# First attention: the token-routing steps interleaved over more groups of heads, the first row maxima placed ahead of the choice of expert

## The chip, the cores and the metric

One core of one Trainium2 chip runs the whole kernel in one launch. The metric is the device time of a run in microseconds. The kernel before was timed in three runs, and one more execution was profiled; the durations in this document come from that profile unless a run is named.

## The reference, cut to what matters

The input is x of 16 x 256 tokens with 128 features. Layer 0 normalises x, runs a causal attention of 16 heads of 8 features with a relative position bias, and multiplies its result by the silu of a top-1 mixture of 8 experts. Layer 1 normalises again, runs a retention-like attention, and a top-2 mixture with a shared expert. The change touches only layer 0:

```python
logits = jnp.einsum('btd,de->bte', x, gate_W) + gate_b
top1 = jnp.argmax(logits, axis=-1).reshape(-1)      # the expert of each token: what the routing steps work out
...
attn = jnp.einsum('bhqd,bhkd->bhqk', q, k) / sqrt(d)     # masked, + bias
w = jax.nn.softmax(attn, axis=-1)                   # needs the row maxima
o = jnp.einsum('bhqk,bhkd->bhqd', w, v)
```

The expert mixture isn't computed with masks, as the reference has it. Each token is sent to a slot of its expert (a scatter in device memory), and the experts then work on tiles of slots. The routing steps turn 32 x 8 logits per partition into those slot numbers (`R.pos[0]`) and into the expert of each tile (`R.tile_expert`).

## The kernel before, in words

The code of layer 0 stands in `first_half`. Each engine has its own written-out order of work, and semaphores join them. Nothing reorders this at run time.

**Start.** x is loaded, measured, normalised and transposed in eight groups of four token tiles. TensorE (PE) also computes the router's logits into one PSUM bank (`p_misc`), and fills its idle time with dummy matmuls (`keep_warm`, L909). SyncE (SP) writes the projected queries and keys to device memory (`spill`) and reads them back rearranged (`stack`), batch by batch.

**Attention.** There are 16 batches of 16 heads, worked in 64 groups of four heads. `n` counts the groups and `x` the head in its group. In loop pass `(n, x)`, PE computes the scores of head x of group n+2 (`score`, L790 and L791) into one of three PSUM banks, then transposes head x of group n (`turn`, L803 to L805). At x = 3 it multiplies the probabilities of group n-1 with the values (`weigh`, L818 and L822). At fixed places it also projects a later batch and turns and projects a finished one (these use `p_misc` from pass (5, 2) on).

VectorE (DVE) makes the row maxima of head x of group n+2 in the same pass (`row_max`, L1140: a custom operation over 256 columns and one over 128, each with a read of its accumulator). PE may be at most three heads ahead of it, as `score` waits for the bank. GpSimd (POOL) subtracts the maxima of three heads of a group in two operations (`subtract_max`, L1436), and ScalarE (ACT) takes the exponent of the fourth head (`exponent`) and of the transposed others (`numerator`, L1048). At fixed passes DVE has further duties: `rest` (L1122), `third_part` (L1128), which SP's `spill` of batch b+2 waits for, `normalise` (L1147, L1150) and `residual` (L1157). They fall mostly in the third group of a batch.

**Routing, on DVE.** After the last logits (`read_logits`, L1218) DVE computes, ahead of every row maximum, the largest logit (`route_best`, L1223), which experts reach it (`route_hits`, L1226 and L1227), the first of them (`route_pick`, L1230 and L1231) and the mask (`route_mask`, L1234). Each waits for the one before it (`step`). PE's two ranking matmuls (`rank`) follow in pass (0, 1). Seventeen further steps (`route_step`, 0 to 16, `route_count` to `route_expert`, L1238 to L1308) follow at one per pass from n = 1, x = 0 to n = 5, x = 0; some are single operations and some are chains of up to four. `route_pos` is step 14, `route_expert` step 16.

**Scatter.** POOL issues 32 indirect DMAs (`scatter`, L506) once the positions are there, spread evenly over the groups n = SCATTER0 = 12 to 61. SP waits for the tile experts after it has issued the last `stack`, and for all 32 scatters before it loads the experts' first tokens.

The expert stage, layer 1's attention and its experts follow in order.

Of the kernel before, what the change touches and what calls it, by code (L numbers as in the profile page):

```python
# [10 lines left out]
ALU = mybir.AluOpType  # L11
ACT = mybir.ActivationFunctionType
X = mybir.AxisListType.X
# [35 lines left out]
KROWS = PARTS * PARTS * HD  # L49
QUAD = 4  # L50
EXP_FIRST = QUAD - 1
ROUTED = 1
WARM_FIRST, WARM_GROUP, WARM_LAST, WARM_MIDDLE = 10, 4, 4, 5
WEIGHED = 3
CLOSE_FROM = 3
SCATTER0 = 12
FILLED = 6
FILLS0, FILLS1 = (-(-(n * SLOTS + HALVES * P) // (P * FILLED)) for n in FULLS)
HALF = H // 2
# [450 lines left out]
def first_half(nc, R, D, f):  # L510
# [7 lines left out]
    with ExitStack() as ctx:  # L518
        sem, sem_m = Sems(nc, ctx), Sems(nc, ctx)

        def sb(name, shape, dt=F32):
            return ctx.enter_context(nc.sbuf_tensor(tag + name, shape, dt))
# [30 lines left out]
        best, first, pos_f = sb("best", [P, NT]), sb("first", [P, NT]), x_stats[:, :, 0]  # L553
        hit, mask_bf = sb("hit", [P, NT, E]), sb("mask_bf", [P, E, NT], BF16)
# [357 lines left out]
        @block.tensor  # L912
        def _(pe):
            pe.wait_ge(s["flags"], 3)
            keep_warm(pe, WARM_FIRST)
            pe.wait_ge(s["flags"], 6)
            turn_x(pe, 0)
            turn_x(pe, 1)
            project(pe, 0)
            values(pe, 0)  # L920
            for g in range(2, NG):
                turn_x(pe, g)
                if g == 4:
                    project(pe, 1)
                gate(pe, g - 2)
                keep_warm(pe, WARM_GROUP)
            project_bv(pe)
            gate(pe, NG - 2)
            keep_warm(pe, WARM_LAST)
            gate(pe, NG - 1)  # L930
            keep_warm(pe, WARM_LAST)
            for x in range(QUAD):
                score(pe, 0, x)
            project(pe, 2)
            for x in range(QUAD):
                score(pe, 1, x)
            for n in range(last):
                b, g = divmod(n, quads)
                for x in range(QUAD):
                    if n + 2 < last:  # L940
                        score(pe, n + 2, x)
                    turn(pe, n, x)
                    if n == 0 and x == 1:
                        rank(pe)
                    if n and x == WEIGHED:
                        weigh(pe, n - 1)
                    if (g, x) == (0, 2) and 0 < b < B - 2:
                        project(pe, b + 2)
                    if (g, x) == (1, 2) and b:
                        turn_o(pe, b - 1)  # L950
                    if (g, x) == (2, 2) and b:
                        turn_on(pe, b - 1)
                    if (g, x) == (3, 1) and b:
                        project_o(pe, b - 1)
                    if (g, x) == (3, 2) and b + 1 < B:
                        values(pe, b + 1)
            weigh(pe, last - 1)
            e_turn(pe, 0)
            e_turn(pe, 1)
            e_up(pe, 0)  # L960
            turn_o(pe, B - 1)
            e_tile(pe, 0)
            turn_on(pe, B - 1)
            e_tile(pe, 1)
            project_o(pe, B - 1)
            for i in range(2, e_tiles):
                e_tile(pe, i)
            tensor_m(pe)
            tensor_2(pe)
# [235 lines left out]
        per_tile = [P, NT, E]  # L1205
# [3 lines left out]
        def step(dve, ins):  # L1209

            done[0] += 1
            ins.then_inc(s["route"], 1)
            dve.wait_ge(s["route"], done[0])
# [7 lines left out]
        def route_best(dve):  # L1221
            dve.wait_ge(s["tables"], 10)
            step(dve, dve.tensor_reduce(best[:], R.logits[:], X, ALU.max))  # L1223

        def route_hits(dve):
            step(dve, dve.tensor_tensor(hit[:], R.logits[:], best[:].unsqueeze(2).to_broadcast(per_tile), ALU.is_equal))  # L1226
            step(dve, dve.tensor_tensor(hit[:], hit[:], em8, ALU.mult))  # L1227

        def route_pick(dve):
            step(dve, dve.tensor_reduce(first[:], hit[:], X, ALU.min))  # L1230
            step(dve, dve.tensor_tensor(R.pick[0][:], em8, first[:].unsqueeze(2).to_broadcast(per_tile), ALU.is_equal))  # L1231

        def route_mask(dve):
            dve.tensor_copy(mask_bf[:].rearrange("p e t -> p t e"), R.pick[0][:]).then_inc(s["mask_ok"], 1)  # L1234

        def route_count(dve):
            dve.wait_ge(s["ranked"], 1)
            dve.tensor_copy(count[:].rearrange("p e t -> p (e t)"), p_misc[:, E * NT:2 * E * NT]).then_inc(s["counted"], 1)  # L1238
            dve.wait_ge(s["counted"], 1)
# [68 lines left out]
            dve.tensor_scalar(R.tile_expert[0:1, 0:ROUTED0], owner[0][0:1, :], float(E - 1), None, ALU.min  # L1308
                              ).then_inc(s["owned"], 1)

        def route_step(dve, n):
            if n == 0:
                route_count(dve)
            elif n == 1:
                route_sum(dve)
            elif n == 2:
                route_rank(dve)
            elif n == 3:
                route_offset(dve)
            elif n == 4:  # L1320
                route_totals(dve)
            elif n == 5:
                route_tiles(dve)
            elif n == 6:
                route_halves(dve)
            elif n == 7:
                route_ends(dve)
            elif n == 8:
                route_starts(dve)
            elif n == 9:  # L1330
                route_beyond(dve)
            elif n == 10:
                route_shift(dve)
            elif n == 11:
                route_slots(dve)
            elif n == 12:
                route_slots_beyond(dve)
            elif n == 13:
                route_hit(dve)
            elif n == 14:  # L1340
                route_pos(dve)
            elif n == 15:
                route_owner(dve)
            elif n == 16:
                route_expert(dve)

        def e_bias(dve, i):
# [22 lines left out]
        @block.vector  # L1370
        def _(dve):
            dve.memset(R.zeros[:], 0.0)
            for g in range(NG):
                measure_x(dve, g)
                if g:
                    shift_x(dve, g - 1)
                if g == 1:
                    scale_w(dve)
                if g == 5:
                    rest(dve, 0, (0, 1))  # L1380
                if g == 6:
                    third_part(dve, 0)
                if g == 7:
                    rest(dve, 1, (0, 1))
            shift_x(dve, NG - 1)
            widen_bv(dve)
            third_part(dve, 1)
            add_bv(dve)
            read_logits(dve)
            route_best(dve)  # L1390
            route_hits(dve)
            route_pick(dve)
            route_mask(dve)
            for m in range(2):
                for x in range(QUAD):
                    row_max(dve, m, x)
            rest(dve, 2, (0, 1))
            for n in range(last):
                b, g = divmod(n, quads)
                for x in range(QUAD):  # L1400
                    if n + 2 < last:
                        row_max(dve, n + 2, x)
                    route_step(dve, QUAD * (n - ROUTED) + x)
                    if (g, x) in ((1, 3), (2, 1)) and 0 < b < B - 2:
                        rest(dve, b + 2, (g - 1,))
                    if (g, x) == (2, 0) and b:
                        normalise(dve, b - 1)
                    if (g, x) == (2, 3) and b + 2 < B:
                        third_part(dve, b + 2)
                    if (g, x) == (3, 2) and b:  # L1410
                        residual(dve, b - 1)
            e_bias(dve, 0)
            normalise(dve, B - 1)
            e_bias(dve, 1)
            e_result(dve, 0)
            e_bias(dve, 2)
            e_result(dve, 1)
            residual(dve, B - 1)
            for i in range(2, e_tiles):
                if i + 1 < e_tiles:  # L1420
                    e_bias(dve, i + 1)
                e_result(dve, i)
                g, at = divmod(i - CLOSE_FROM, 2)
                if 0 <= g < NG:
                    if at == 0:
                        measure(dve, g)
                    else:
                        close(dve, g)
            vector_m(dve)
            vector_2(dve)  # L1430
# [69 lines left out]
        def _(pool):  # L1500
# [46 lines left out]
            for n in range(last):  # L1547
# [5 lines left out]
                if fill_of(n) is not None:  # L1553
                    fill_ids(pool, fill_of(n))
                if n == SCATTER0:
                    for u in range(2):
                        pool.wait_ge(fill_sent[u], 16 * len(range(u, FILLS0, 2)))
                    pool.wait_ge(s["routed"], 1)
                at, steps = n - SCATTER0, last - 2 - SCATTER0
                if 0 <= at < steps:  # L1560
# [679 lines left out]
```

## Time and profile before

| what | value |
| --- | --- |
| three runs | 635.6, 638.77, 640.62 us; median 638.77 |
| profiled execution | 638.5 us, of which its span is 636.7 us |
| PE busy | 581.5 us (91%) |
| DVE busy | 451.2 us (71%) |
| ACT busy | 380.4 us (60%) |
| POOL busy | 420.1 us (66%) |
| mean granted TensorE clock | 0.963 |

Times in the rows count from the start of the span. In the chain of waits that ended last, PE holds 56% of the span and DVE 17%. The first attention runs from about 31 to 285 us.

### The profile page before, as it was taken

To read this page: it belongs to the slowest core of one execution; us is meant where nothing else is said; L and a number is where in the kernel's file an instruction comes from. 1 tells how busy PE (TensorE), PEld (TensorE's weight loads), DVE (VectorE), ACT (ScalarE), POOL (GpSimd) and SP (SyncE) were. 2 spreads that over 40 slices of the span, in tenths; PEclk is the share of its full clock that TensorE was granted. 3 is DMA by queue.
4 is the path that set the end of the run, shared out by engine and by line. 5 is a ranking of instruction groups with operands and counts; after the bars stand their busy time and mean duration, and the time that the engine had idled before them with its cause. 6 is when DMAs were issued, how large, how long until landed. Compare 5 with 4: busy or idle time off the path is not lost.

```text
span 636.7 us, 15136 instructions
## 1 busy us (share of the span) xinstructions
PE 581.5 (91%) x4724; PEld 475.8 (75%) x4724; DVE 451.2 (71%) x1896; ACT 380.4 (60%) x925; POOL 420.1 (66%) x481
## 2 busy tenths in 40 slices
PE   7987899999999999999988918999799799999996
PEld 4765677777777777769887805888689799999982
DVE  6489977777777777745798739488999544444477
ACT  6644787888888878775343428444688543333332
POOL 8464577787887778863767559003777777777750
PEclk8967999999999999999999967899999899999999
DMA  7634645545545445734777731000114658898476
GB/s 250 185 103 133 201 130 172 162 149 165 165 152 149 150 152 165 222 102 129 234 240 232 245 117 39 0 2 20 51 57 137 226 166 248 249 276 266 159 234 205
DMA packets 67998, 102.44 MB, mean 161 GB/s; under 512 B 9328, under 2 KB 45808, under 8 KB 67920
## 3 DMA queue, kind: packets, MB, share of 16 engines
q1 hardware_dynamic: 58016, 76.68, 41.2%
q0 software_dynamic: 7168, 16.40, 7.1%
q10 hardware_dynamic: 2736, 8.41, 3.3%
q8 instruction: 39, 0.64, 0.4%
q14 instruction: 39, 0.32, 0.2%
HBM read 68.27 MB, written 33.18 MB: 159 GB/s over the span
## 4 chain that ended last, share of the span: by engine, by line
PE 56%; DVE 17%; POOL 10%; DMA 6%; issue 6%; ACT 4%; SPq 1%; DVEq 0%; POOLq 0%; ACTq 0%
PE a_p_s L1749 7%; POOL slots L1665 7%; PE a_p_s L790 4%; PE a_p_o L818 4%; PE a_p_t L803 4%; PE a_p_t L805 3%; PE a_p_t L804 3%; DMA a_stacks<-parts 3%; PE a_p_misc L1761 3%; PE a_p_t L1749 2%; PE a_p_s L881 2%; PE a_p_qk L1761 2%; PE a_p_t L896 2%; PE a_p_o L822 2%; PE a_p_s L791 2%
## 5 line engine op out<-in xcount | busy, mean ns | idle before, releaser
L1665 POOL DMA_INDIRECT slots<-k_xn,k_pos x64 | 67.2, 1050 | 58.3 <-DVE k_pos L474 39.2
L1140 DVE CUSTOM_DVE_ANT_0 a_high<-a_p_s,f_shared 128x256 f32<-128x256 f32 x168 | 70.6, 420 | 31.8 <-PE a_p_s L791 31.4
L1436 POOL TENSOR_TENSOR a_high<-a_high,a_top 128x768 f32<-128x768 f32 x42 | 61.8, 1471 | 34.6 <-DVE a_top L1140 34.2
L1048 ACT ACTIVATE a_prob_more<-a_p_t 128x384 f32<-128x384 f32 x128 | 63.1, 495 | 30.2 <-PE a_p_t L805 28.3
L790 PE MATMUL a_p_s<-a_stacks 72*128 72x256 bf16 x256 | 72.3, 284 | 8.3 <-DVE a_top L1140 6.1
L1984 DVE TENSOR_TENSOR a_e_ws<-a_p_s,a_e_ws 128x512 f32<-128x512 f32 (+1 forms) x39 | 25.1, 643 | 53.2 <-ACT a_e_ws L1894 53.2
L1479 POOL DMA_INDIRECT tok<-a_fill,a_e_ids x39 | 39.0, 1001 | 31.6 <-DVE a_fill L1367 20.6
L791 PE MATMUL a_p_s<-a_stacks 72*128 72x128 bf16 x256 | 57.0, 223 | 0.0
L1749 PE MATMUL a_p_s<-a_fill,a_stacks 128*128 128x256 f32 (+1 forms) x236 | 53.3, 362 | 0.0
L1436 POOL TENSOR_TENSOR f_cos_sin<-f_cos_sin,a_top 128x768 f32<-128x768 f32 x22 | 32.3, 1469 | 28.9 <-DVE a_top L1140 28.7
L1672 POOL DMA_INDIRECT tok<-a_e_ws,a_e_ids x43 | 41.8, 973 | 13.1 <-issue 12.8
L983 ACT ACTIVATE f_shared<-f_shared 128x512 f32<-128x512 f32 (+1 forms) x46 | 25.2, 565 | 41.1 <-DVE f_shared L1354 40.9
L803 PE MATMUL a_p_t<-k_ident,a_low 128*128 128x128 f32 x168 | 48.2, 287 | 0.4 <-ACT f_w_sh L1048 0.3
L1140 DVE CUSTOM_DVE_ANT_0 f_cos_sin<-a_p_s,f_shared 128x256 f32<-128x256 f32 x88 | 37.2, 423 | 15.7 <-PE a_p_s L791 15.5
L1140 DVE CUSTOM_DVE_ANT_0 a_low<-a_p_s,f_shared 128x128 f32<-128x128 f32 x168 | 48.0, 286 | 0.0
L790 PEld LDWEIGHTS a_p_s<-a_stacks 72*128 72x128 bf16 x256 | 25.6, 100 | 30.0 <-DVE a_top L1140 20.3
L804 PE MATMUL a_p_t<-k_ident,a_high 128*128 128x128 f32 x168 | 46.3, 275 | 0.0
L805 PE MATMUL a_p_t<-k_ident,a_high 128*128 128x128 f32 x168 | 46.2, 275 | 0.0
L1140 DVE DVE_READ_ACCUMULATOR2_ANT a_top<- 128x1 f32 x512 | 42.5, 83 | 0.0
L1749 PEld LDWEIGHTS a_p_s<-a_fill,a_stacks 128*128 128x128 f32 x236 | 40.0, 192 | 3.4
L1048 ACT ACTIVATE f_w_sh<-a_p_t 128x384 f32<-128x384 f32 x64 | 31.3, 491 | 18.1 <-PE a_p_t L805 15.8
L818 PE MATMUL a_p_o<-a_prob_more,a_va 128*32 128x256 f32 x384 | 40.1, 386 | 0.0
(365 smaller groups left out, 1835.2 us busy)
## 6 DMA issues: line engine op xcount, KB each, us to landing
a_stacks<-parts SPq DMA_DIRECT2D x64, 288.0 KB
a_stacks<-in_W SPq DMA_DIRECT2D x39, 384.0 KB, 4.4
a_e_ws<-in_W SPq DMA_DIRECT2D x23, 514.0 KB, 3.5
slots<-a_fill ACTq DMA_DIRECT2D x19, 432.0 KB, 2.4
parts<-a_part SPq DMA_DIRECT2D x32, 192.0 KB, 2.4
a_stacks<-slots SPq DMA_DIRECT2D x29, 144.0 KB, 4.1
a_fill<-slots SPq DMA_DIRECT2D x19, 144.0 KB, 3.1
k_x<-in_x SPq DMA_DIRECT2D x8, 256.0 KB, 4.7
```

What stands on the lines that cost most here:

```text
L790: pe.matmul(p_s[n % banks][:, 0:S], q[:, P:S], k, start=True, stop=True)
L791: pe.matmul(p_s[n % banks][:, S:S + P], q[:, 0:P], k[:, 0:P], start=True, stop=True).then_inc(s["scored"], 1)
L803: pe.transpose(bank[:, 0:P], low[r][:, x, :], R.ident[:])
L804: pe.transpose(bank[:, P:S], high[r][:, x, 0:P], R.ident[:])
L805: pe.transpose(bank[:, S:S + P], high[r][:, x, P:S], R.ident[:]).then_inc(s["turned"], 1)
L818: return pe.matmul(p_o[32 * x:32 * (x + 1), S * i2:S * (i2 + 1)], va[b % 2][:, 0, i1, i2, x, :], prob[m % 2][x][:, 0:S], start=start, stop ...
L1048: act.activation(prob[m % 2][x], p_t[n % 2][:, 0:S + P], ACT.Exp, scale=-1.0).then_inc(s["prob_ok"], 1)
L1140: dve.tensor_tensor_reduce(out=out[:, x, :], in0=p_s[n % banks][:, cols], in1=bias_q[:, h, at], scale=-1.0, scalar=3.0e38, op0=ALU.add, op ...
L1436: pool.tensor_tensor(arg[:, 0:subtracted, :], arg[:, 0:subtracted, :], top[r][:, t, 0:subtracted].unsqueeze(2).to_broadcast([P, subtracted ...
L1665: pool.indirect_dma_start(D["slots1"], bass.IndirectOffsetOnAxis(ap=R.pos[n][:, t:t + 1], axis=0), R.xn[:, t, :], None).then_inc(done, 16)
L1672: pool.indirect_dma_start(D["tok1"], bass.IndirectOffsetOnAxis(ap=m.ids[r][:, k:k + 1], axis=0), y_out[r][:, k, :], None).then_inc(sent[r] ...
L1749: mm = pe.matmul(ph[u][c // 2][:, c % 2 * SLOTS:c % 2 * SLOTS + n], w[r][:, c * P:(c + 1) * P], x_t[u][:, 0:n], start=True, stop=True)
```

## The change

The row maxima of groups 0 and 1 now follow directly after the largest logit. The next operations (equality, hits, first, pick, mask) become steps of the interleaving. `route_step` is called in every pass from (0, 0) on, with h = 4n + x. Up to h = 18 it does one step at every second pass, from h = 20 on one at every third: is_best at h = 0, hits 2, first 4, pick 6, mask 8, nothing at 10 and 12, count 14, sum 16, rank 18, offset 20, totals 23, tiles 26, halves 29, ends 32, starts 35, beyond 38, shift 41, slots 44, slots_beyond 47, hit 50, pos 53, owner 56, expert 59. PE's ranking matmuls move from pass (0, 1) to (2, 3). The 32 scatters are spread over the groups 18 to 61. Every operation remains.

```diff
-ROUTED = 1
+ROUTE_RANK, ROUTE_EVERY = 10, 3
-SCATTER0 = 12
+SCATTER0 = 18
...
-                    if n == 0 and x == 1:
+                    if n == 2 and x == 3:
                         rank(pe)
...
+        def route_is_best(dve):
+            step(dve, dve.tensor_tensor(hit[:], R.logits[:], best[:].unsqueeze(2).to_broadcast(per_tile), ALU.is_equal))
+
         def route_hits(dve):
-            step(dve, dve.tensor_tensor(hit[:], R.logits[:], best[:].unsqueeze(2).to_broadcast(per_tile), ALU.is_equal))
             step(dve, dve.tensor_tensor(hit[:], hit[:], em8, ALU.mult))
 
+        def route_first(dve):
+            step(dve, dve.tensor_reduce(first[:], hit[:], X, ALU.min))
+
         def route_pick(dve):
-            step(dve, dve.tensor_reduce(first[:], hit[:], X, ALU.min))
             step(dve, dve.tensor_tensor(R.pick[0][:], em8, first[:].unsqueeze(2).to_broadcast(per_tile), ALU.is_equal))
...
-        def route_step(dve, n):
+        def route_step(dve, h):
+            if h < 2 * ROUTE_RANK:
+                n = h // 2 if h % 2 == 0 else -1
+            else:
+                n = ROUTE_RANK + (h - 2 * ROUTE_RANK) // ROUTE_EVERY if (h - 2 * ROUTE_RANK) % ROUTE_EVERY == 0 else -1
...
             route_best(dve)
-            route_hits(dve)
-            route_pick(dve)
-            route_mask(dve)
             for m in range(2):
                 for x in range(QUAD):
                     row_max(dve, m, x)
...
-                    route_step(dve, QUAD * (n - ROUTED) + x)
+                    route_step(dve, QUAD * n + x)
```

## Rows read from the trace of the kernel before

**Rows 1.** The page: clock in 40 slices of the span.
```profile
PEclk8967999999999999999999967899999899999999
```

**Rows 2.** Windows: stretch and length, busy time by engine (instructions), granted clock, DMA.
```profile
33.25:48.00 14.75, 13.49 (x87) 10.16 (x87) 12.66 (x71) 7.60 (x18) 9.81 (x11) 0.65 0.34 109
48.00:69.97 21.97, 16.45 (x154) 11.53 (x153) 21.11 (x94) 11.71 (x30) 10.11 (x13) 0.84 0.53 165
84.88:99.87 14.99, 14.93 (x164) 11.20 (x163) 11.74 (x71) 12.40 (x32) 10.26 (x11) 1.00 0.43 132
43.20:67.91 24.71, 19.18 (x173) 13.63 (x172) 23.71 (x101) 14.53 (x36) 12.11 (x16) 0.85 0.46 144
```

**Rows 3.** Windows: four successive groups of heads, and one late group.
```profile
84.88:88.82 3.94, 3.89 (x44) 2.77 (x43) 3.91 (x20) 3.57 (x10) 1.55 (x3) 1.00 0.19 77
88.82:92.25 3.43, 3.43 (x42) 2.83 (x41) 2.64 (x19) 2.73 (x8) 3.43 (x4) 1.00 0.47 141
92.25:96.20 3.95, 3.95 (x42) 2.91 (x41) 2.39 (x16) 2.65 (x6) 3.40 (x4) 1.00 0.41 127
96.20:99.87 3.67, 3.67 (x42) 2.69 (x41) 2.81 (x18) 3.45 (x9) 1.88 (x3) 1.00 0.69 188
257.95:261.04 3.09, 3.08 (x38) 2.23 (x37) 2.31 (x17) 2.53 (x6) 2.89 (x4) 1.00 0.29 96
```

**Rows 4.** Timeline of DVE at the start: start us, us, engine line op.
```profile
30.62 0.42 DVE L1223 TENSOR_REDUCE a_best<-k_logits 128x32 f32<-128x256 f32 x1
...
33.25 0.62 DVE L1140 CUSTOM_DVE_ANT_0 f_cos_sin<-a_p_s,f_shared 128x256 f32<-128x256 f32 x1
...
39.16 0.88 DVE L1122 SCALAR_TENSOR_TENSOR a_p_qk<-a_p_qk,k_b_qk,a_part 128x256 f32<-128x256 f32 x2
```

**Rows 5.** Timeline of PE: in brackets the idle time before, and who ended it.
```profile
34.14 0.40 PE L790 MATMUL a_p_s<-a_stacks 72*128 72x256 bf16 x1 [2.65 <-DVE a_top L1140]
```

**Rows 6.** Windows: two stretches at the lower clock.
```profile
34.14:38.55 4.41, 4.05 (x17) 2.55 (x17) 3.23 (x23) 1.55 (x4) 2.85 (x3) 0.50 0.68 189
...
54.30:61.10 6.80, 5.34 (x35) 3.86 (x36) 6.46 (x30) 2.28 (x7) 2.74 (x4) 0.50 0.50 161
```

**Rows 7.** Timeline of DVE: row maxima back to back, and two routing steps.
```profile
34.01 0.42 DVE L1140 CUSTOM_DVE_ANT_0 f_cos_sin<-a_p_s,f_shared 128x256 f32<-128x256 f32 x1
...
34.56 0.42 DVE L1140 CUSTOM_DVE_ANT_0 f_cos_sin<-a_p_s,f_shared 128x256 f32<-128x256 f32 x1
...
43.76 0.42 DVE L1238 COPY a_counted<-a_p_misc 128x256 f32<-128x256 f32 x1
...
58.56 0.42 DVE L1285 TENSOR_TENSOR a_counted<-a_counted,a_shift_by 128x256 f32<-128x256 f32 x1
```

**Rows 8.** Timeline of DVE: five long routing operations, and L1261, of L1265's shape.
```profile
47.07 0.90 DVE L1251 TENSOR_TENSOR a_counted<-a_counted 128x256 f32<-128x256 f32 x1
...
50.16 0.17 DVE L1261 TENSOR_SCALAR a_rows<-a_tiles 128x8 f32<-128x8 f32 x1
...
51.12 1.47 DVE L1265 TENSOR_SCALAR a_rows<-a_tiles 128x8 f32<-128x8 f32 x1
...
53.42 1.17 DVE L1269 TENSOR_TENSOR a_gap<-k_caps,a_ends 128x2 f32<-128x2 f32 x1
...
59.58 1.01 DVE L1288 TENSOR_TENSOR a_counted<-a_counted,a_start 128x256 f32<-128x256 f32 x1
...
63.86 1.23 DVE L1298 CAST k_pos<-a_x_stats 128x32 int32<-128x32 f32 x1
```

**Rows 9.** Timeline of POOL: a smaller and a larger one of its subtractions.
```profile
43.29 0.83 POOL L1436 TENSOR_TENSOR a_low<-a_low,a_top 128x384 f32<-128x384 f32 x1
...
51.09 1.47 POOL L1436 TENSOR_TENSOR a_high<-a_high,a_top 128x768 f32<-128x768 f32 x1 [2.34 <-DVE a_top L1140]
```

**Rows 10.** Waits of PE, 80 to 280 us: us in total, times, longest.
```profile
PE a_p_s L790 <- DMA a_stacks<-parts: 1.6, 3, 0.8
```

**Rows 11.** Groups of instructions on POOL, 85 to 280 us: busy, mean ns, idle before.
```profile
L506 POOL DMA_INDIRECT slots<-k_xn,k_pos x31 | 30.8, 994 | 5.0 <-issue 4.9
```

More of the change, by code:

```diff
@@ L1309, in route_expert @@
                               ).then_inc(s["owned"], 1)
-        def route_step(dve, n):
-            if n == 0:
+        def route_step(dve, h):
[3 more added lines that the diff above has]
+                n = ROUTE_RANK + (h - 2 * ROUTE_RANK) // ROUTE_EVERY if (h - 2 * ROUTE_RANK) % ROUTE_EVERY == 0 else -1
+            if n == 0:
+                route_is_best(dve)
+            elif n == 1:
+                route_hits(dve)
+            elif n == 2:
+                route_first(dve)
+            elif n == 3:
+                route_pick(dve)
+            elif n == 4:
+                route_mask(dve)
+            elif n == 7:
                 route_count(dve)
-            elif n == 1:
+            elif n == 8:
                 route_sum(dve)
-            elif n == 2:
+            elif n == 9:
                 route_rank(dve)
-            elif n == 3:
+            elif n == ROUTE_RANK:
                 route_offset(dve)
-            elif n == 4:
+            elif n == ROUTE_RANK + 1:
                 route_totals(dve)
-            elif n == 5:
+            elif n == ROUTE_RANK + 2:
                 route_tiles(dve)
-            elif n == 6:
+            elif n == ROUTE_RANK + 3:
                 route_halves(dve)
-            elif n == 7:
+            elif n == ROUTE_RANK + 4:
                 route_ends(dve)
-            elif n == 8:
+            elif n == ROUTE_RANK + 5:
                 route_starts(dve)
-            elif n == 9:
+            elif n == ROUTE_RANK + 6:
                 route_beyond(dve)
-            elif n == 10:
+            elif n == ROUTE_RANK + 7:
                 route_shift(dve)
-            elif n == 11:
+            elif n == ROUTE_RANK + 8:
                 route_slots(dve)
-            elif n == 12:
+            elif n == ROUTE_RANK + 9:
                 route_slots_beyond(dve)
-            elif n == 13:
+            elif n == ROUTE_RANK + 10:
                 route_hit(dve)
-            elif n == 14:
+            elif n == ROUTE_RANK + 11:
                 route_pos(dve)
-            elif n == 15:
+            elif n == ROUTE_RANK + 12:
                 route_owner(dve)
-            elif n == 16:
+            elif n == ROUTE_RANK + 13:
                 route_expert(dve)
```

## The prediction

> **What bounds the kernel now.** I read the page first. The clock line has its first dip at the start of the attention [rows 1]. The windows then split the attention into batches of four groups of heads. From 70 us on the batches are alike. In the one from 84.88 to 99.87 PE is busy 14.93 of 14.99 us at the full clock and DVE 11.74, so PE sets the pace and DVE has some 3.2 us to spare. The two batches ahead of that are different: 14.75 us at a clock of 0.65 with PE busy 13.49, and 21.97 us in which DVE is busy 21.11 and PE only 16.45 [rows 2]. There DVE is the bound, and the routing steps are what it has there and not later.
>
> Group by group the steady batch takes 3.94, 3.43, 3.95 and 3.67 us. DVE fills 3.91 us of the first (third_part, normalise and one rest fall in it) but only 2.64, 2.39 and 2.81 of the others [rows 3]. So the room for routing steps is uneven: none in every fourth group.
>
> **Part 1, the head start.** The row maxima begin at 33.25 us. The largest logit starts at 30.62 and takes 0.42 [rows 4], 0.03 more for its semaphore. The scores are there by then, so the maxima begin at about 31.07: **2.2 us** earlier. These five operations are not saved but come back in passes 0 to 8.
>
> **Part 2, batches 0 and 1.** They last from 33.25 to 69.97, that is 36.7 us [rows 2]. After the change:
> - Groups 0 and 1: eight row maxima at 34.56 - 34.01 = 0.55 us [rows 7], 4.4 us, and rest at 0.88 [rows 4]: 31.1 to 36.4.
> - Groups 2 and 3: 2.2 us of maxima, two steps of 0.45 (0.42 [rows 7] and the semaphore) and 0.1 for a wait: 3.2 us each, DVE-bound. To 42.8. PE at the full clock needs no more (3.09 for a plain group [rows 3]).
> - Group 4: 2.2, the mask at 0.7, third_part 0.6, 0.5 of wait: 4.0. Group 5 has one step; PE's 3.5 rules (3.43 in rows 3). Group 6: PE's 3.95. Group 7: PE's 3.67.
> - Together 42.8 + 15.1 = 57.9 against 69.97: **12.0 us** earlier, part 1 included.
>
> In this sum stands the clock. PE idled 2.65 us until the first maximum [rows 5], and the clock granted next, from 34.14 to 38.55, was half [rows 6]; it was half again from 54.30 to 61.10 [rows 6], after a stretch in which DVE held PE up. After the change the first hole is about 0.5 us long and the second isn't there, so I take the upper level, 2.4 GHz, throughout. If the first dip stays, batch 0 takes its 14.75 us again and not 42.8 - 31.1 = 11.7: 3.0 us lost.
>
> **Part 3, what is given back later.** From tiles to expert, twelve steps move into groups that are PE-bound now. The stretch 43.20 to 67.91, 24.7 us, held all seventeen old steps [rows 2]; 17 maxima at 0.55 and one third_part take 10.0, the steps 14.7. Of this 4.4 us is waiting: the five long operations took 0.90, 1.47, 1.17, 1.01 and 1.23 where their forms need 0.42, 0.17, 0.17, 0.42 and 0.17 [rows 7, 8]. L1265 started 0.03 us after a subtraction of POOL's and ended with it [rows 8, 9]. So 10.3 us is work, 2.5 of it in the first five steps, and **7.8 us** in the twelve.
>
> They fall in groups 8 to 16, two steady batches and one first group. Spare there: 2 x 3.2 us [rows 2]. PE feels DVE's lag only beyond about 1.8 us, as it is three heads of 0.93 us ahead. So work alone, 7.8 - 6.4 = 1.4, would cost nothing. What counts is how long steps wait for POOL, which is busy with the two subtractions, 1.47 + 0.83 = 2.3 us, of each 3.7 [rows 9], from just behind the third maximum. By place: a step at x = 2 starts ahead of POOL (free, but a chain can be caught by its last operation, as L1265 was, 1.1 us); at x = 3 it waits some 0.9; at x = 0 some 0.65; at x = 1 some 0.3. Three, three and three of the twelve stand at x = 3, 0 and 1, and one chain at x = 2: 2.7 + 2.0 + 0.9 + 1.1 = 6.7 us at most, none at least. In the trace of before, the same twelve waited 1.30 + 1.00 + 0.59 + 1.06 = 3.95. I take 4, the nearest. Since spare time isn't where it is wanted (owner and expert, with all duties, fall into group 16), I count all of the 4 and another 0.5 as lost: **4.5 us**.
>
> The Trainium skill (SBUF — State Buffer, "Who interferes with whom") states that a VectorE operation with two SBUF inputs, and one in a two-port mode, is blocked for the whole of a GpSimd operation that started first, while a reduce or one with a single SBUF input isn't. The trace agrees: L1238, which reads PSUM, took 0.42 from 43.76 on, with POOL subtracting from 43.29 to 44.12 [rows 7, 9]; the five long ones are of the blocked kinds.
>
> **Moves costed at nothing.** The ranking matmuls stand in PE's queue at (2, 3), 0.4 us for both ahead of a weigh. The mask is made at (2, 0) and the count asked for at (3, 2), so none waits. Their bank is wanted by others from (5, 2), the rank step is at (4, 2). The positions come at (13, 1), POOL wants them at group 18. SP wants the tile experts after its last stack. All of these are covered by five passes and more, except that mask to ranking has three: without that cover PE would stand for up to 0.5 us once. POOL issues 32 scatters of 0.99 us [rows 11] over 44 groups in place of 50: 2.3 + 0.73 x 0.99 = 3.0 us of a group's 3.7. Its last one stays in group 61, so the end of the attention is as it was, and what follows shifts as one.
>
> **Sum.** 12.0 - 4.5 = 7.5 us earlier. The profiled execution took 638.5 us, 0.3 under the median of 638.77, so 638.5 - 7.5 = **631.0 us**. The ends: no waiting, 12.0 earlier, 626.5; every wait at its full price, 12.0 - 6.7 = 5.3 earlier, 633.2; that and the first dip, 636.2.
>
> **The rivals.**
> - *Forecast*, half of the waits, 628 to 632.4: 45%.
> - *Hidden waits*: PE's lead swallows all; 12.0 earlier, 626.5. For it: PE is busy 3.89 of 3.94 us in the very group in which DVE has no room [rows 3], so a lag of DVE's is swallowed today. Against: DVE spares only 0.03 us there, and three of the twelve steps fall into groups of that kind. 15%.
> - *Every step waits for POOL*, the skill's rule at its full weight in this denser interleaving, 6.7 us by the places above: 633.2. 18%.
> - *The early clock dip stays* on top of the forecast: 631.0 + 3.0 = 634.0. For it: the 4.05 us of PE's work in the 4.41 behind the hole were at half clock [rows 6]; at the full one it has gaps again, since DVE leads there. 8%.
> - *DVE was never the wall*: the stacks of batch 2 or ACT held batch 1, the steps merely filled their time, and just the head start stays: 638.5 - 2.2 = 636.3. Against: DVE busy 21.11 of 21.97. 9%.
> - *Slower*: the stacks of queries and keys come too late. PE waited for them three times, 0.8 us at the longest [rows 10]. Scatter traffic is denser, and every fill is packed into a shorter stretch. Were all 15 later batches to begin with such a wait, 15 x 0.8 - 1.6 = 10.4 us are lost: 631.0 + 10.4 = 641.4. It decides from (7.5 + 1.6) / 15 = 0.6 us per batch. Against: three hits in 15 under almost that traffic. 5%.
>
> **Numbers.** The range from 626 to 635.6 takes in the first four and leaves out most of the last two. One per cent, about what a measurement of this kernel can tell from no change, is 632.4 or less for faster and 645.2 or more for slower. Faster: forecast and hidden waits, 0.60. Within: 0.18 + 0.08 + 0.09 + the slower case's 0.03 below 645.2, 0.38. Slower by over 1%: its other 0.02.
>
> **What would show it.** In the new trace: the first L1140 near 31.1 and PE's idle time before its fourth score under 1 us; no half clock between 33 and 61; the maxima of group 4 begin near 43 (48.00 now), of group 8 near 58 (69.97 now), of group 12 near 75 (84.88 now). Part 3 is right if batches 2 and 3 grow from 14.9 to about 16 to 17 us each with PE waiting for L1140, and steps at x = 3 and x = 0 show 0.8 to 1.3 us where 0.42 is needed. The prediction is wrong if group 8 starts after 62, if batches 2 and 3 stay at 14.9 (then more is won), if PE waits for stacks in most batches, or if time after the attention moves by itself.

## The result and the profile after

The changed kernel took 634.56 us in the median of 14 runs (632.13 to 640.11), the kernel before 640.36 in 14 runs taken with them (635.52 to 644.82). The ratio is **0.9927, 95% interval 0.9903 to 0.9951**: 4.7 us less (3.1 to 6.2), where 7.5 us were forecast. The quotient of the two medians, 0.9909, lies inside the interval. The profiled execution took 636.19 us, its span 634.5.

Single executions scatter by several us outside the attention, and by up to 3 us inside it (shown with the scatters below), so I count from the start of `route_best` (L1223), whose code and everything ahead of it are unchanged. It started at 30.62 us before [rows 4] and at 35.26 here. The program ahead of it is the same, and of the 14 profiles of this study eleven have it between 30.6 and 31.4, one at 33.5 and two at 35.2. So the changed kernel's profile began its attention 4.6 us late by chance. Counting from the first row maximum of group 63 to the end, the study's profiles differ by up to 6 us as well (357.4 to 363.1), in code that they don't change; the kernel below that leaves steps out, and so works on other rows there, took 363.3.

The windows of the changed kernel show batches 0 to 4 (columns as in rows 2):

```profile
36.00:47.71 11.71, 9.34 (x82) 6.21 (x80) 11.57 (x69) 6.95 (x17) 9.16 (x10) 1.00 0.30 88
47.71:62.81 15.10, 14.99 (x163) 10.85 (x162) 14.27 (x75) 12.28 (x32) 12.59 (x15) 1.00 0.66 219
62.81:80.52 17.71, 14.55 (x156) 10.40 (x156) 17.19 (x85) 12.13 (x30) 8.64 (x10) 1.00 0.50 166
80.52:95.76 15.24, 15.16 (x164) 11.07 (x163) 14.97 (x77) 12.23 (x31) 10.71 (x11) 1.00 0.52 154
95.76:114.36 18.60, 15.23 (x164) 11.22 (x163) 15.30 (x76) 12.73 (x32) 10.52 (x12) 1.00 0.40 116
```

The first two lines answer to 14.75 and 21.97 us [rows 2]: 11.71 and 15.10, at the full clock. From `route_best` to group 8 it is 27.55 us against 39.35, **11.8 us less**. Then come 17.71, 15.24 and 18.60, 51.55 together, where before the three took 44.83: **6.7 us given back**. I call this stretch **groups 8 to 20**: from the first row maximum of group 8 to that of group 20. Before, it was this line, with PE busy almost throughout:

```profile
69.97:114.80 44.83, 44.11 (x483) 33.06 (x481) 35.34 (x212) 36.69 (x93) 32.64 (x34) 1.00 0.52 159
```

In the first and the last batch of it PE is now busy only 14.55 and 15.23 us. The rest of the attention, to group 63, took 162.2 us against 160.7: 1.5 us more. 11.8 - 6.7 - 1.5 = 3.6 us are gained by this profile from `route_best` to group 63.

At the front, on PE, the first hole is 0.56 us long (2.65 in rows 5), and the next projections run at the full clock:

```profile
36.70 0.28 PE L790 MATMUL a_p_s<-a_stacks 72*128 72x256 bf16 x1 [0.56 <-DVE a_top L1140]
36.82 0.22 PE L791 MATMUL a_p_s<-a_stacks 72*128 72x128 bf16 x1
36.88 0.65 PE L766 MATMUL a_p_qk<-k_xt,k_w_qkv 128*128 128x256 f32 x2
```

In groups 8 to 20 routing operations answer to rows 8, with the same forms. On DVE's timeline:

```profile
66.23 1.02 DVE L1265 TENSOR_SCALAR a_rows<-a_tiles 128x8 f32<-128x8 f32 x1
...
75.05 1.10 DVE L1280 TENSOR_TENSOR a_start<-a_ends,a_rows 128x16 f32<-128x16 f32 x1
76.18 0.74 DVE L1281 TENSOR_TENSOR a_shift_by<-a_start,a_ends 128x8 f32<-128x8 f32 x1
76.96 0.17 DVE L1282 TENSOR_TENSOR a_start<-a_start,a_upto 128x7 f32<-128x7 f32 x1
...
100.86 1.11 DVE L1310 TENSOR_SCALAR a_owner<-a_owner 128x23 f32<-128x23 f32 x1
102.00 0.76 DVE L1311 TENSOR_TENSOR a_owner<-a_owner 128x23 f32<-128x23 f32 x1
```

and on POOL's:

```profile
74.65 1.47 POOL L1451 TENSOR_TENSOR a_high<-a_high,a_top 128x768 f32<-128x768 f32 x1 [1.72 <-DVE a_top L1140]
76.08 0.83 POOL L1451 TENSOR_TENSOR a_low<-a_low,a_top 128x384 f32<-128x384 f32 x1
```

Forms that need 0.17 us take 0.74 to 1.11, all but L1282. L1280 ends at 76.15 and L1281 at 76.92, as POOL's larger and smaller subtraction do (76.12 and 76.91): one chain of four is caught by both. I call **step waits** the sum, over the 25 operations of the twelve steps from tiles to expert, of what each took beyond the shortest time of its form. It is 6.2 us here and 4.1 before.

What PE waited for from 62 to 115 us (us in total, times, longest):

```profile
PE a_p_misc L849 <- DVE a_o_n L1150: 2.8, 2, 1.8
PE a_p_s L790 <- DVE a_top L1140: 1.7, 2, 1.2
PE a_p_s L790 <- DMA a_stacks<-parts: 1.2, 2, 0.7
PE a_p_qk L779 <- DVE a_part L1128: 0.9, 1, 0.9
```

Before, the same batches held one such wait, 0.6 us for `normalise`. Only 1.7 us of the 6.6 is for a row maximum, and 1.2 is for stacks. Most is for `normalise` (a_o_n) and `third_part` (a_part), duties in front of which a routing step stands in DVE's queue. Ahead of the two late `normalise` stood these, which need 0.17 and 0.53 us:

```profile
61.45 0.92 DVE L1259 TENSOR_TENSOR a_total<-a_upto 128x7 f32<-128x7 f32 x1
...
96.33 1.14 DVE L1305 TENSOR_TENSOR a_counted<-k_tile_row,a_ends 128x368 f32<-128x368 f32 x1
```

The first is of `totals`, a step ahead of the twelve, and isn't in the 6.2 us.

### The profile page after: what moved, and what is told of

The parts are those of the page before. It is cut to its first block, busy times and chain, and to the rows that moved or that the text cites. A ratio compares the mean times of both kernels' runs of the same rounds, so it can differ in the third digit from the quotient of the medians.

```text
span 634.5 us, 15141 instructions
## 1 busy us (share of the span) xinstructions
PE 580.1 (91%) x4724; PEld 473.0 (75%) x4724; DVE 452.2 (71%) x1896; ACT 381.4 (60%) x925; POOL 422.8 (67%) x481
## 4 chain that ended last, share of the span: by engine, by line
PE 51%; DVE 19%; POOL 13%; DMA 8%; issue 6%; ACT 2%; SPq 1%; DVEq 0%; POOLq 0%
POOL slots L1680 7%; PE a_p_s L1764 7%; DMA a_stacks<-parts 4%; PE a_p_o L818 3%; PE a_p_s L790 3%; PE a_p_t L803 3%; POOL tok L1494 3%; PE a_p_t L805 2%; PE a_p_t L804 2%; PE a_p_t L1764 2%; PE a_p_misc L1776 2%; PE a_p_qk L1776 2%; PE a_p_s L881 2%; DVE a_high L1140 2%; PE a_p_o L822 2%
## 5 line engine op out<-in xcount | busy, mean ns | idle before, releaser
L790 PE MATMUL a_p_s<-a_stacks 72*128 72x256 bf16 x256 | 70.5, 277 | 8.0 <-DMA a_stacks<-parts 4.2
L791 PE MATMUL a_p_s<-a_stacks 72*128 72x128 bf16 x256 | 55.6, 218 | 0.0
```

Of the source, the lines that this page charges most:

```text
L790: pe.matmul(p_s[n % banks][:, 0:S], q[:, P:S], k, start=True, stop=True)
L791: pe.matmul(p_s[n % banks][:, S:S + P], q[:, 0:P], k[:, 0:P], start=True, stop=True).then_inc(s["scored"], 1)
```

## The experiments

The theory after the result: the spreading, not the head start alone, took away the wall of batches 0 and 1; what was given back is routing steps held while POOL works, in passes where it subtracts. The rivals: the mere work of the steps in groups without room; the denser scatters. Twelve kernels were run, four to a chip session, each session with its own runs of the kernel before.

### Each half of the change alone

Head start alone (dense steps, scatters as before):

```diff
-            if h < 2 * ROUTE_RANK:
-                n = h // 2 if h % 2 == 0 else -1
-            else:
-                n = ROUTE_RANK + (h - 2 * ROUTE_RANK) // ROUTE_EVERY if ...
+            n = h if h < 5 else h - 1 if h >= 8 else -1
...
-                    if n == 2 and x == 3:
+                    if n == 1 and x == 3:
                         rank(pe)
```

> Head start alone: the first row maxima follow the largest logit as in the changed kernel, but the routing steps stay dense, one per pass from pass (0,0) to (6,0), and the scatters start at group 12 as before. Theory (the spreading carries the gain, the wall of groups 2 to 7 is VectorE's sum of work): VectorE has the same work in one unbroken stretch and saves only its few idle times at the start, so 0 to 2 us faster than before, and group 12 starts at most 2 us earlier, counted from the largest logit. Rival (the hole in TensorE's work and the half clock behind it were what cost): most of the changed kernel's gain, 4 us or more, is here already.

Ratio 1.0016 (0.9977 to 1.0055). Its batches 0 and 1:

```profile
31.68:45.78 14.10, 10.57 (x79) 6.50 (x78) 12.68 (x72) 6.71 (x16) 10.93 (x11) 0.88 0.36 116
45.78:69.20 23.42, 16.48 (x168) 11.02 (x166) 22.49 (x95) 14.16 (x35) 11.69 (x15) 1.00 0.51 159
```

DVE is busy 22.49 of 23.42 us: part of the five steps that left the front is paid in the wall. Group 8 came 38.25 us after `route_best`, 39.35 before, so 1.1 us of the head start was left. Group 12 came 55.9 us after it, 54.3 before. The loss is in the batch between: PE waited there for `normalise`, 0.6 us before, and now

```profile
PE a_p_misc L849 <- DVE a_o_n L1150: 2.8, 1, 2.8
```

as the last step, `expert`, stands directly ahead of that `normalise` here. By the runs the head start alone is worth nothing; that it was slower to group 12, and not a little faster, was not expected.

Spreading alone (the five operations ahead of the first maximum, as before):

```diff
-                    if n == 2 and x == 3:
+                    if n == 0 and x == 1:
                         rank(pe)
...
-            if n == 0:
-                route_is_best(dve)
...
+            if n < 5:
+                pass
...
             route_best(dve)
+            route_is_best(dve)
+            route_hits(dve)
+            route_first(dve)
+            route_pick(dve)
+            route_mask(dve)
```

> Spreading alone: the choice of expert and the mask stay ahead of the first row maximum as before, the other steps stand at the changed kernel's passes, scatters from group 18. Theory: the first hole of 2.65 us and the half clock behind it stay, so batch 0 takes 14 to 15 us; batch 1 takes about 15 as in the changed kernel; against before 1 to 4 us faster. Rival (the head start carries it): no gain.

Ratio 0.9965 (0.9932 to 0.9997), 2.2 us less, within the 1 to 4 expected. Batch 0 took 12.42 us, not the expected 14 to 15; the half clock stayed, but shorter (mean clock 0.73 against 0.65 in rows 2), and four of the changed kernel's steps aren't in this batch. Batch 1 took 15.45. It gives back even more than the changed kernel: 52.3 us for groups 8 to 20, of which 1.6 are PE's waits for stacks (1.2 there), step waits 6.3.

### Work or waiting: only the pass changes

Four kernels put the steps from offset on at every fourth pass, all behind the same head of the group. Among the four, work and density are equal; only the place against POOL's subtractions differs. (The changed kernel has a step at every third pass.)

```diff
-                n = ROUTE_RANK + (h - 2 * ROUTE_RANK) // ROUTE_EVERY if (h - 2 * ROUTE_RANK) % ROUTE_EVERY == 0 else -1
+                n = ROUTE_RANK + (h - 2 * ROUTE_RANK) // QUAD if h % QUAD == 1 else -1
```

with 1, 3, 2 and 0 as the last number.

> The changed kernel, with its steps from offset on placed at every fourth pass, always behind the second head's maximum (x = 1), where the subtractions of GpSimd are over at TensorE's pace. Theory (what was given back after group 8 is steps waiting for GpSimd, 6.2 us in the changed kernel's trace): the twelve steps from tiles to expert wait under 2 us together, groups 8 to 20 take 3 to 5 us less than in the changed kernel, and the whole is 8 to 10 us faster than before. Rival (it is their mere work in groups without room, or their semaphores): no different from the changed kernel and from the kernel with x = 3, about 5 us faster than before.

> As the kernel with x = 1, the same steps at every fourth pass, but always behind the fourth head's maximum (x = 3), just where GpSimd has begun its larger subtraction. Same work, same density. Theory of the waits: 8 to 12 us of waiting in the twelve steps, groups 8 to 20 at least 5 us longer than with x = 1, the whole 0 to 4 us faster than before. Rival (mere work): equal to x = 1 within 1 us.

> As the kernel with x = 1, the same steps at every fourth pass but behind the third head's maximum (x = 2), just ahead of GpSimd's larger subtraction. Theory: operations that come first in their pass are free, chains of two to four are caught once by the subtraction that starts 0.3 us later, so the twelve steps wait 4 to 6 us (tiles, halves, ends, starts, owner or expert), none of them single ones; the whole 5 to 8 us faster than before, between x = 1 and x = 3. Rival (mere work): equal to x = 1 and x = 3, which are already 8 us apart.

> As the kernel with x = 1, but the steps behind the first head's maximum (x = 0), when GpSimd has begun its smaller subtraction and is busy for some 0.7 us more. Theory: first operations wait 0.5 to 0.7 us each, later ones of a chain not at all, so the twelve steps wait 4 to 7 us, and the whole is 4 to 7 us faster than before.

| kernel | step waits, us | groups 8 to 20, us | ratio to before |
| --- | --- | --- | --- |
| x = 1 | 0.8 | 45.9 | 0.9855 (0.9807 to 0.9903) |
| x = 0 | 5.7 | 49.1 | 0.9853 (0.9793 to 0.9912) |
| changed kernel | 6.2 | 51.5 | 0.9927 (0.9903 to 0.9951) |
| x = 2 | 9.6 | 54.4 | 1.0010 (0.9977 to 1.0044) |
| x = 3 | 13.6 | 54.7 | 0.9986 (0.9955 to 1.0018) |

Among the four the stretch grows with the waits, 9 us from end to end, with the same operations in each. Mere work as the cause falls. The 9 us are not all step waits: PE's waits for stacks in the stretch were 0, 0, 0.4 and 1.4 us at x = 1, 0, 2 and 3 (1.2 in the changed kernel), and the clock fell to half behind PE's holes, at x = 2 once, from 84 to 90 us. The stretch also ends before the last step, which stands behind a maximum of group 20 in these four. From `route_best` to group 63 they took 235.2, 237.3, 243.6 and 247.5 us, in this order, and before 244.9. By the timed runs x = 0 isn't apart from x = 1, nor x = 2 from x = 3.

The windows over groups 8 to 19 of x = 1 and x = 3, in this order:

```profile
57.96:103.83 45.87, 45.45 (x490) 33.64 (x488) 42.01 (x235) 37.24 (x94) 28.34 (x30) 1.00 0.54 172
...
60.51:115.23 54.72, 49.54 (x494) 36.48 (x493) 52.57 (x235) 38.64 (x96) 30.17 (x31) 0.94 0.44 139
```

DVE "is busy" 52.57 us in place of 42.01 with the same work, as a waiting operation counts as busy. At x = 3 the clock fell twice to half behind PE's holes, the first time behind a wait for stacks of 1.42 us, the second behind one of 1.86 for `third_part`. The x = 1 kernel is a better version than the changed one: its stretch is 5.7 us shorter, and the intervals of the two ratios only touch.

Four expectations missed in part. At x = 1 the stretch was to be 3 to 5 us shorter than in the changed kernel (5.7), and at x = 3 the steps were to wait 8 to 12 us (13.6). At x = 2 I had counted one catch per chain, 4 to 6 us in all, and the kernel was to be 5 to 8 us faster than before; it wasn't faster. Its starts chain shows three catches:

```profile
79.73 0.17 DVE L1280 TENSOR_TENSOR a_start<-a_ends,a_rows 128x16 f32<-128x16 f32 x1
79.93 1.45 DVE L1281 TENSOR_TENSOR a_shift_by<-a_start,a_ends 128x8 f32<-128x8 f32 x1
81.42 0.75 DVE L1282 TENSOR_TENSOR a_start<-a_start,a_upto 128x7 f32<-128x7 f32 x1
82.20 1.19 DVE L1283 TENSOR_TENSOR a_rows<-a_rows,a_upto 128x7 f32<-128x7 f32 x1
```

The first operation is free, the next waits out the larger subtraction, the third the smaller one, the fourth the operation behind it. Here POOL got its next operation in between each two of the chain. Single operations at x = 2 were free, as expected. And x = 0, within its range of step waits, came out faster by ratio than was expected (9 us, not 4 to 7); the runs of before in its session have a median of 641.1 us, and by its own profile, from `route_best` to group 63, it is 7.6 us ahead of before.

### Making POOL busy where the steps are free

To x = 1, with DVE's program untouched, POOL gets one more operation behind its subtractions in groups 5 to 17 (not 10):

```diff
                     subtract_max(pool, n + 2)
+                if 5 <= n < SCATTER0 and n != 10:
+                    pool.wait_ge(s["spare"], n - (n > 10) - 4)
+                    pool.tensor_tensor(e_ws[:, 0:2 * S], e_ws[:, 2 * S:4 * S], e_ws[:, 2 * S:4 * S], ALU.subtract).then_inc(s["spare"], 1)
```

and in the other kernel `pool.memset(e_ws[:, 0:4 * S], 0.0)` in its place. Both also clear that buffer once at the start, which gives the first count of `spare`.

> The kernel with x = 1, VectorE's program untouched, with one more operation on GpSimd behind the subtractions of each of the groups 5 to 17 (not 10): a tensor_tensor of 128x512 over an idle buffer, both inputs read from SBUF, about 1.3 us, so GpSimd is busy in pass x = 1 too. Theory (steps wait while GpSimd reads SBUF, the pass as such is nothing): the twelve steps wait 5 us or more together, against under 1, and groups 8 to 20 take 3 us or more longer. Rival (it is the pass, or the semaphores of the steps): waits under 1.5 us, groups 8 to 20 unchanged within 1 us.

> The same with a memset of 128x1024 of that buffer in place of the tensor_tensor: GpSimd is as busy, but reads nothing. By the Trainium skill (SBUF — State Buffer, Who interferes with whom) a VectorE operation with two SBUF inputs contends with a GpSimd instruction that reads SBUF, not with one that only writes it. If so, the two-input steps don't wait here (under 0.1 us each); the tensor_scalar and cast steps may. If any GpSimd work holds them, the waits are as with the tensor_tensor. If GpSimd's mere lateness is what hurts, groups 8 to 20 are longer here too, without waits in the steps.

The operations took 1.03 to 1.36 and 0.95 to 0.96 us. With the reading one the step waits are 5.6 us and groups 8 to 20 take 48.3, with the writing one 3.5 and 46.4, with none 0.8 and 45.9. Ratios 0.9851 (0.9786 to 0.9916) and 0.9824 (0.9759 to 0.9889). The reading operation lengthened the stretch by 2.4 us, under the 3 expected, probably as PE's lead hides part; its step waits are as expected. The timed runs don't separate the two from x = 1. The step waits rose with DVE's program unchanged, so it is POOL's work that holds the steps, not the pass.

The `ends` chain beside the reading operation (75.51 to 76.55 on POOL), and then beside the memset (70.90 to 71.86):

```profile
75.63 0.93 DVE L1273 TENSOR_TENSOR a_gap<-k_caps,a_ends 128x2 f32<-128x2 f32 x1
76.60 0.16 DVE L1275 TENSOR_REDUCE a_gap<-a_gap 128x1 f32<-128x2 f32 x1
```

```profile
70.21 0.80 DVE L1272 TENSOR_TENSOR_SCAN a_ends<-a_rows,k_zeros 128x16 f32<-128x16 f32 x1
71.05 0.16 DVE L1273 TENSOR_TENSOR a_gap<-k_caps,a_ends 128x2 f32<-128x2 f32 x1
```

L1273 has two SBUF inputs. It waited 0.76 us beside the reader and nothing in the middle of the memset. (The scan ahead of it waited for a subtraction, 70.14 to 70.97.) What the memset held were one-input operations, each otherwise at 0.17 or 0.19:

```profile
67.09 0.86 DVE L1269 TENSOR_SCALAR a_rows<-a_tiles 128x8 f32<-128x8 f32 x1
```

and likewise L1265, L1310 and the cast L1302, 2.0 us together. This is what the Trainium skill (SBUF — State Buffer, "Who interferes with whom") states: two SBUF inputs contend with GpSimd's reads alone, copies, casts and tensor_scalar in their two-port modes with any of its operations.

### The steps left out

`route_tiles` to `route_slots_beyond`, eight steps, replaced by nothing:

```diff
             elif n == ROUTE_RANK + 2:
-                route_tiles(dve)
+                pass
...
             dve.memset(R.zeros[:], 0.0)
+            dve.memset(ends[:], 0.0)
```

> The changed kernel without the eight steps from tiles to slots_beyond: ends is set to zero once, and tokens go to positions sorted by expert but without tile padding, so the expert stage works on other rows. Only groups 8 to 20 are read. With nothing but hit, pos, owner and expert left, theory: groups 8 to 15 take two steady batches, 29.9 us, against 33.0 in the changed kernel; group 16 with owner and expert stays at 7 to 8 us, as its waits are its own. Rival (something other than these steps holds groups 8 to 15, such as later stacks): they stay over 31.5.

Groups 8 to 15 took 30.1 us (14.91 and 15.19) against 33.0, and the batch of group 16, which keeps owner and expert, 17.9 against 18.6, with 0.5 and 0.7 us of waiting for stacks in it; before it took 14.9. So these eight steps are the loss of batches 2 and 3, and two steps that fall among a batch's duties make most of that of batch 4.

### The order inside a pass

```diff
                     if n + 2 < last:
                         row_max(dve, n + 2, x)
-                    route_step(dve, QUAD * n + x)
                     if (g, x) in ((1, 3), (2, 1)) and 0 < b < B - 2:
...
                         residual(dve, b - 1)
+                    route_step(dve, QUAD * n + x)
```

> The changed kernel with the routing step of a pass placed behind the pass's other duties of VectorE (rest, normalise, third_part, residual) in place of ahead of them; same passes. In the changed kernel TensorE waited 2.8 us for normalise and 0.9 for third_part in groups 8 to 20. Theory (part of the loss is that a waiting step stands ahead of a duty that TensorE needs, where the lead of three heads doesn't help): these 3.7 us of waits go, the steps still wait 4 to 6 us for GpSimd, 2 to 4 us faster than the changed kernel. Rival (VectorE is simply over its time there, whatever the order): the waits move to the row maxima, no faster than the changed kernel by over 1 us.

Ratio 0.9905 (0.9872 to 0.9938), and 49.6 us for groups 8 to 20 against 51.5. The steps still wait 5.0 us. PE's waits in that stretch:

```profile
PE a_p_s L790 <- DVE a_top L1140: 2.6, 4, 1.2
PE a_p_misc L849 <- DVE a_o_n L1150: 0.7, 2, 0.5
```

`third_part` is gone from the list and `normalise` is down from 2.8 to 0.7; a part, 0.9 us, went over to the row maxima. All of the gain is in the batch of group 16, 16.7 us against 18.6, where the changed kernel also waited 0.7 us for stacks and this one didn't. So the order is worth 1.2 to 1.9 us of the profile where steps wait. By the timed runs alone the two kernels aren't apart, as their intervals overlap.

The same with x = 1:

> The kernel with x = 1, with the routing step also placed behind the other duties of its pass. In the kernel with x = 1 the twelve steps wait under 1 us and TensorE waits for VectorE almost nowhere, so nothing is left for the order to win: 9 to 10 us faster than before, equal to x = 1. Rival (order is a gain of its own, 2 to 3 us, as between the changed kernel and the one with its steps behind the duties): 11 to 12 us faster than before.

**Ratio 0.9764 (0.9719 to 0.9810): 625.8 us, the fastest of the study and faster than both kernels.** Its batch 0, batch 1 and groups 8 to 19:

```profile
31.71:43.42 11.71, 9.34 (x82) 6.21 (x80) 11.57 (x69) 6.95 (x17) 9.15 (x10) 1.00 0.38 124
43.42:57.75 14.33, 14.11 (x155) 10.14 (x154) 12.96 (x74) 11.69 (x30) 12.16 (x15) 1.00 0.68 212
57.75:103.00 45.25, 45.00 (x490) 33.60 (x488) 42.24 (x234) 37.09 (x93) 28.16 (x29) 1.00 0.56 172
```

PE is busy 45.00 of 45.25 us, and 44.83 was the stretch before any step stood there: hardly anything is left to win here. From `route_best` to group 63 it is 11.4 us ahead of before, x = 1 alone 9.7. The ratio's 15 us are more than either expectation (9 to 10, or 11 to 12) and more than the attention of its profile accounts for. The profile is also 3.8 us shorter behind group 63, where executions scatter; why all six runs were so fast stays open. A gain of the order over x = 1 isn't settled: the stretch gives 0.6 us, and the two ratios come from different sessions.

### The scatters

```diff
-SCATTER0 = 12
+SCATTER0 = 18
```

in the kernel before, nothing else.

> The kernel before with the 32 scatters over groups 18 to 61 in place of 12 to 61, nothing else. In the changed kernel TensorE waited 4.2 us for the stacks of queries and keys after 60 us, before the change 1.6. If the denser scatters cause it, this kernel shows 3 to 5 us of such waits and is 1 to 3 us slower than before. If the waits come from VectorE's third_part being late, or are chance, it shows 1 to 2.5 us and no difference in time.

Ratio 1.0027 (0.9993 to 1.0062). PE waited 1.9 us for the stacks after 60 us, 1.66 of it at once:

```profile
86.19 0.28 PE L790 MATMUL a_p_s<-a_stacks 72*128 72x256 bf16 x1 [1.66 <-DMA a_stacks<-parts]
```

No scatter had been issued by then. The clock then fell behind this hole, and the next batch has it at 0.90:

```profile
86.10:102.50 16.40, 16.24 (x162) 12.00 (x162) 11.77 (x70) 11.71 (x30) 9.12 (x8) 0.90 0.44 134
```

So groups 8 to 20 took 48.1 us here, 3.2 more than in the profile of before, though neither a step nor, in this kernel, a scatter falls into it. That is how far one wait for stacks can move this stretch in a single profile, so a difference of this size is read together with the list of waits. The scatters didn't cause it, and moving them has no measurable cost. These waits summed to 1.4 to 5.8 us over the study's profiles without order: 1.6 before, 4.2 in the changed kernel, 3.3 at x = 1, 5.8 at x = 3, 1.4 at x = 0. The 1.5 us that the changed kernel's profile loses after group 20 are of this kind (3.1 us of waits there against 1.6). Whether a late `third_part` adds to them stays open.

## Why the prediction was right or wrong

- **What bounds batches 0 and 1: right.** DVE's sum was the wall. Taking the steps apart gave 11.71 and 15.10 us; the working had 11.7 and 15.1.
- **Part 1, 2.2 us: nearly.** 1.9, as the first maximum waited 0.32 us for PE's scores. That the five operations come back was right too: with the head start alone 1.1 us of it was left at group 8, and nothing at group 12.
- **Clock: right.** The granted clock is 1.00 in every window from 35 us to the end of the attention. Its price, 3.0 us, is of the right size: with the hole left in, spreading alone took 12.42 us for batch 0, 0.7 more than the changed kernel, though four steps of 0.46 us each, 1.8 in all, weren't in it.
- **Part 3, 4.5 us: wrong in size, and the step that failed.** The stretch grew by 6.7 us. Two terms were mis-sized, the waits of the steps and the 0.5 us for owner and expert among a batch's duties. The step waits were 6.2 us and not the 4 that I took from the trace of before. In the dense order of before four operations of the twelve steps were caught at some length, in the changed kernel nine; why the dense order meets POOL less often wasn't tested. The count by place, 6.7 at most, was the better one, and its rival had 18%. That its 6.7 equals the loss is luck, as the loss isn't the waits alone. And "PE feels DVE's lag only beyond 1.8 us" leaves out the duties. (Nor do three heads of 0.93 us, its stated ground, make 1.8; they make 2.8, and no run measured the lead.) A step ahead of `normalise` or `third_part` reaches PE directly: 3.7 of PE's 6.6 us of waits. In batches 2 and 3 the steps waited 4.1 us and 3.1 were lost; in batch 4, where owner and expert stand ahead of such duties, they waited 2.1 and 3.7 were lost, 0.7 of it for stacks. Catches per chain were underrated as well: the steps at x = 3 waited 3.7 us, not 2.7. Luck in the changed kernel's places hid that, as those at x = 1 waited nothing, where 0.9 was counted.
- **Moves costed at nothing: right** for the ranking matmuls, which PE and DVE never waited for, the positions (written at 94.0 us, the first scatter at 123.2) and the scatters.
- **After the attention "shifts as one": not to be judged by one profile.** The change stands ahead of it, and the scatter between executions there, 6 us, covers any answer.

In sum 12.0 - 4.5 should have been 11.8 - 6.7, 5.1 us, within the measured 3.1 to 6.2; the forecast 7.5 is not. The median lay inside the range, at its slower end. A gain of over 1% had 60%; the 0.7% measured is in the part that had 38%.

## What to carry to other kernels

When small VectorE operations are woven into a pipeline, choose the place against GpSimd's schedule, not only against the load: the same steps cost 1 us where GpSimd had just finished and 10 where it was starting, a fallen clock and a wait for stacks included. Put them behind the duties that TensorE waits for directly, and don't put chains of small dependent operations where GpSimd is about to start, as each link can be caught anew. Beware of "busy" time on VectorE: it holds the waiting, so a second profile with another placement tells more than a sum.

## What the hardware showed that was not expected

- A chain of four small operations (128x16 to 128x7) took 3.6 us in place of 0.7 (0.17, 1.45, 0.75, 1.19): three successive catches by GpSimd.
- A two-input tensor_tensor ran in 0.16 us in the middle of a 0.96 us memset on GpSimd, where a tensor_tensor on GpSimd held it for 0.76 us more; a tensor_scalar of 128x8 was held by the memset, 0.86 us.
- The same program ahead of `route_best` took between 30.6 and 35.3 us in single executions, as much as the change itself was worth.
